# Query and key halves stacked with both high copies side by side, by one repeating cast

### What is the reference?

```python
# layer 0, attention (L = 128 tokens, 16 heads of 16)
qn = q / jnp.maximum(jnp.linalg.norm(q, axis=-1, keepdims=True), 1e-12) * sm
kn = k / jnp.maximum(jnp.linalg.norm(k, axis=-1, keepdims=True), 1e-12)
scores = jnp.einsum('bhqd,bhkd->bhqk', qn, kn) + attn_bias
p = jax.nn.softmax(scores, axis=-1)
...
x = x + attn(_ln(x) * (scale1 + 1.0) + shift1) * gamma1
h = _gelu_tanh((_ln(x) * (scale2 + 1.0) + shift2) @ Wfc1.T + bfc1)
x = x + (h @ Wfc2.T + bfc2) * gamma2
# layer 1, attention (16 query heads, 4 key heads)
q = q * cos + _rotate_half(q) * sin
k = k * cos + _rotate_half(k) * sin
scores = jnp.einsum('bhtd,bhsd->bhts', q, k_exp) / jnp.sqrt(HEAD_DIM)
scores = jnp.where(mask[None, None], -jnp.inf, scores)
attn = jax.nn.softmax(scores, axis=-1)
return x + attn_times_v @ Wo.T
```

### What does the change do?

The stack becomes one flat row of 16-column pieces. A query's 64 columns are now high, high, low and the piece of the maxima's columns; a key's slot begins 16 columns earlier in the row and holds low, high, high and the constant's piece, so that in the row the two high copies of every head, query or key, are pieces 0 and 1 of each 64. The three products are the same, in another order. ScalarE's one cast of each attention reads its input twice (a broadcast axis) and writes both copies; VectorE's four copies and their semaphore are gone. The two terms of tmpC are added by scalar_tensor_tensor in place of tensor_tensor. The loop over six middle turns is written out, the waits for a free bank are kept in a list while the program is built, and step names lose their parity arguments; the order of steps on the engines is the same otherwise.

```diff
-        stkA = sb("stkA", [128, 2, H, 64], F16)
+        stkA = sb("stkA", [128, 2 * H * 64], F16)
...
-        stkC = sb("stkC", [128, H + KV, 64], F16)
+        stkC = sb("stkC", [128, (H + KV) * 64], F16)
...
-        def turns(eng, body, before_loop=None):
-            for t in range(PEEL):
-                body(t, t % 2)
-            if before_loop:
-                before_loop()
-            with eng.Fori(PEEL, LOOP_END - 1, 2) as t:
-                body(t, PEEL % 2)
-                body(t + 1, (PEEL + 1) % 2)
-            for t in range(LOOP_END, LAST):
-                body(t, t % 2)
+        def turns(body):
+
+            for t in range(LAST):
+                body(t)
...
+        def slots(stk, first, count):
+
+            start = first * 64 - (16 if first >= H else 0)
+            return stk[:, start:start + count * 64]
+
+        def part(stk, first, count, k):
+
+            return slots(stk, first, count).rearrange("p (h k d) -> p h k d", k=4, d=16)[:, :, k, :]
...
-                pool.tensor_tensor(stkA[:, k, :, 16 + 16 * k:32 + 16 * k],
-                                   tmpA[:].rearrange("p (k h d) -> p k h d", k=2, d=D)[:, k], stkA[:, k, :, 0:16],
+                pool.tensor_tensor(part(stkA, H * k, H, 2 - 2 * k),
+                                   tmpA[:].rearrange("p (k h d) -> p k h d", k=2, d=D)[:, k], part(stkA, H * k, H, 1),
                                    ALU.subtract).then_inc(sems["A", "lo"], 1)
...
-                act.copy(stkA[:, :, :, 0:16].rearrange("p k h w -> p (k h) w"), heads16(tmpA[:])
+                act.copy(stkA[:].rearrange("p (h k d) -> p h k d", k=4, d=16)[:, :, 0:2, :],
+                         heads16(tmpA[:]).unsqueeze(2).broadcast_to([128, 2 * H, 2, D])
                          ).then_inc(sems["A", "hi"], 1)
...
-                act.copy(stkC[:, :, 0:16], heads16(tmpC[:])).then_inc(sems["C", "hi"], 1)
+                act.copy(stkC[:].rearrange("p (h k d) -> p h k d", k=4, d=16)[:, :, 0:2, :],
+                         heads16(tmpC[:]).unsqueeze(2).broadcast_to([128, H + KV, 2, D])).then_inc(sems["C", "hi"], 1)
...
-            def dup_A(b):
-
-                dve.wait_ge(sems["A", "hi"], b + 1)
-                dve.tensor_copy(stkA[:, 0, :, 32:48], stkA[:, 0, :, 0:16]).then_inc(sems["A", "dup"], 1)
-                dve.tensor_copy(stkA[:, 1, :, 16:32], stkA[:, 1, :, 0:16]).then_inc(sems["A", "dup"], 1)
...
-                dve.tensor_tensor(tmpC[:], rot1[:], rot2[:], ALU.add).then_inc(sems["C", "tmp"], 1)
-
-            def dup_C(b):
-                dve.wait_ge(sems["C", "hi"], b + 1)
-                dve.tensor_copy(stkC[:, 0:H, 32:48], stkC[:, 0:H, 0:16]).then_inc(sems["C", "dup"], 1)
-                dve.tensor_copy(stkC[:, H:, 16:32], stkC[:, H:, 0:16]).then_inc(sems["C", "dup"], 1)
+                dve.scalar_tensor_tensor(tmpC[:], rot1[:], 1.0, rot2[:], ALU.mult, ALU.add).then_inc(sems["C", "tmp"], 1)
...
                 pe.wait_ge(sems["A", "lo"], 2 * (b + 1))
-                pe.wait_ge(sems["A", "dup"], 2 * (b + 1))
-                bank_free(pe, "tr", turn)
+                take("tr", {"A": b})
                 for kq in range(2):
                     for t in range(8):
                         ins = pe.transpose(S[1][:, kq, t * 64:(t + 1) * 64].bitcast(F16),
-                                           stkA[:, kq, 2 * t:2 * t + 2, :].rearrange("p h w -> p (h w)"), idh[:])
+                                           slots(stkA, H * kq + 2 * t, 2), idh[:])
```

More of the change, by code:

```diff
@@ L203, in wait @@
         def wait(eng, s, n):
-            if isinstance(n, int) and n <= 0:
+            if n <= 0:
                 return
             eng.wait_ge(s, n)
-        USES = {
[7 rows of a table removed]
[L219 to L223, removed]
-        }
@@ L225, in block_pair @@
[L225 to L240, removed]
@@ L242, in stages @@
-        def stages(turn):
-            return [s for s, k in OFF.items() if not isinstance(turn, int) or 0 <= turn - k < NB]
-        def turns(eng, body, before_loop=None):
-            for t in range(PEEL):
-                body(t, t % 2)
-            if before_loop:
-                before_loop()
-            with eng.Fori(PEEL, LOOP_END - 1, 2) as t:
-                body(t, PEEL % 2)
-                body(t + 1, (PEEL + 1) % 2)
-            for t in range(LOOP_END, LAST):
-                body(t, t % 2)
+        HOME = {
+            "xt_A": (0, "x32"), "v": (0, "v"), "fc1b": (0, "ub"), "pv_C": (0, "ou"),
+            "ot": (1, "oe"), "o_A": (1, "upd"), "fc1a": (1, "ua"), "qkv": (1, "tmp v"), "tr_k": (1, "evk"),
+            "ut_C": (1, "on"),
+            "fc2": (2, "upd"), "qk": (2, "tmp"), "pv_A": (2, "ou"), "ut_A": (2, "on"),
+            "xt_MC": (3, "x32"), "ct": (3, "cev"), "o_C": (3, "res"), "tr_q": (3, "evq"),
+            "p0": ("S0", "e0"), "s0": ("S0", "m0"),
+            "p1": ("S1", "e1"), "tr": ("S1", "evq"), "s1": ("S1", "m1"),
+        }
@@ L259, in at @@
+        BANK = {use: bank for use, (bank, _) in HOME.items()}
+        def stages(turn):
+            return [s for s, k in OFF.items() if 0 <= turn - k < NB]
+        def turns(body):
+            for t in range(LAST):
+                body(t)
         def at(b):
-            return bass.ds(b, 1) if not isinstance(b, int) else slice(b, b + 1)
+            return slice(b, b + 1)
         def xrow(b):
@@ L336, in turn_sp @@
                                  ).then_inc(y_out, 16)
-            turns(sp, turn_sp)
+            turns(turn_sp)
             sp.wait_ge(y_out, 16 * NB)
@@ L343, in _ @@
         def _(pool):
-            pool.memset(stkA[:, :, :, 48:64], 0.0).then_inc(p_pool, 1)
-            pool.memset(stkC[:, :, 48:64], 0.0).then_inc(p_pool, 1)
+            pool.memset(stkA[:], 0.0).then_inc(p_pool, 1)
+            pool.memset(stkC[:], 0.0).then_inc(p_pool, 1)
             pool.memset(V["A"][:], 1.0).then_inc(p_pool, 1)
@@ L349, in _ @@
             pool.wait_ge(p_pool, 5)
-            pool.memset(stkA[:, 1, :, 48:50], CSCALE).then_inc(p_pool, 1)
-            pool.memset(stkC[:, H:H + KV, 48:50], CSCALE).then_inc(p_pool, 1)
+            pool.memset(part(stkA, H, H, 3)[:, :, 0:2], CSCALE).then_inc(p_pool, 1)
+            pool.memset(part(stkC, H, KV, 3)[:, :, 0:2], CSCALE).then_inc(p_pool, 1)
             def low(stage, b):
@@ L379, in low_parts_A @@
                 pool.wait_ge(sems["A", "hi"], b + 1)
-                pool.tensor_tensor(stkA[:, k, :, 16 + 16 * k:32 + 16 * k],
-                                   tmpA[:].rearrange("p (k h d) -> p k h d", k=2, d=D)[:, k], stkA[:, k, :, 0:16],
+                pool.tensor_tensor(part(stkA, H * k, H, 2 - 2 * k),
+                                   tmpA[:].rearrange("p (k h d) -> p k h d", k=2, d=D)[:, k], part(stkA, H * k, H, 1),
                                    ALU.subtract).then_inc(sems["A", "lo"], 1)
             def low_parts_C(b, k):
-                hs = slice(0, H) if k == 0 else slice(H, H + KV)
+                first, count = ((0, H), (H, KV))[k]
                 pool.wait_ge(sems["C", "hi"], b + 1)
-                pool.tensor_tensor(stkC[:, hs, 16 + 16 * k:32 + 16 * k], heads16(tmpC[:])[:, hs], stkC[:, hs, 0:16],
+                pool.tensor_tensor(part(stkC, first, count, 2 - 2 * k), heads16(tmpC[:])[:, first:first + count],
+                                   part(stkC, first, count, 1),
                                    ALU.subtract).then_inc(sems["C", "lo"], 1)
@@ L393, in low_gelu, with turn_pool @@
                 pool.tensor_tensor(GLo[:], Z[:], GH[:], ALU.subtract).then_inc(sems["M", "glo"], 1)
-            def turn_pool(turn, par):
+            def turn_pool(turn):
                 on_ = stages(turn)
@@ L419, in turn_pool @@
                     low_gelu(b["M1"])
-            turns(pool, turn_pool)
+            turns(turn_pool)
         @block.scalar
@@ L555, in evacuate_A, with evacuate_C @@
                 wait(act, sems["A", "p1"], b - 1)
-                act.copy(qk["A"][:, par, :].bitcast(U32), S[1][:].rearrange("p a b -> p (a b)").bitcast(U32)
+                act.copy(qk["A"][:, b % 2, :].bitcast(U32), S[1][:].rearrange("p a b -> p (a b)").bitcast(U32)
                          ).then_inc(sems["A", "evq"], 1)
-            def evacuate_C(b, par, what):
+            def evacuate_C(b, what):
                 act.wait_ge(sems["C", "tr"], b + 1)
@@ L567, in evacuate_C, with turn_act @@
                     act.copy(dst[:, H * 32:], G[:, BANK["tr_k"], 0:KV * 32].bitcast(U32)).then_inc(sems["C", "evk"], 1)
-            def turn_act(turn, par):
+            def turn_act(turn):
                 on_ = stages(turn)
@@ L602, in turn_act @@
                 if "A1" in on_:
[L603 removed]
+                    values_A(b["A1"])
                 if "M1" in on_:
@@ L640, in _ @@
             act.wait_ge(p_dve, ADA1)
-            turns(act, turn_act)
+            turns(turn_act)
         @block.vector
@@ L827, in head_scales @@
                 wait(dve, sems["A", "tmp"], b)
```

(161 more changed lines are left out.)

65 lines of the change are left out of this document (29 added, 36 removed), and 7 rows, old and new, of the table USES.

### What did one profiled run look like?

The page is one execution under the profiler, slowest core; times in us unless marked ns, Lnnn a source line. Parts: engine busy times, 40 slices in busy tenths (PEclk is TensorE's granted clock), DMA queues, the critical chain, the costliest instruction groups (busy, mean ns, idle before and its releaser), DMA issues. The chain is left out here.

```text
span 491.2 us, 12103 instructions
## 1 busy us (share of the span) xinstructions
PE 382.6 (78%) x4109; PEld 264.7 (54%) x4109; DVE 348.9 (71%) x974; ACT 305.7 (62%) x643; POOL 153.5 (31%) x203
## 2 busy tenths in 40 slices
PE   0277464768787979898898989898989889778655
PEld 0252333446565656666665757576666657455432
DVE  2626759575568697988879797979797876776441
ACT  1012344555757687877879797979797786773332
POOL 2001111133425253444352525344353325322100
PEclk9997677759597999999999999999999999988577
DMA  7931010101010100101010100101010100000000
GB/s 228 372 119 28 22 44 2 45 1 43 1 47 1 45 1 4 55 4 56 4 54 11 44 31 24 53 1 53 3 56 5 55 16 23 33 13 1 13 13 21
DMA packets 14710, 20.21 MB, mean 41 GB/s; under 512 B 3204, under 2 KB 9512, under 8 KB 14408
## 3 DMA queue, kind: packets, MB, share of 16 engines
q1 hardware_dynamic: 12582, 17.17, 10.6%
q10 hardware_dynamic: 2082, 2.44, 1.5%
HBM read 17.18 MB, written 2.16 MB: 39 GB/s over the span
## 5 line engine op out<-in xcount | busy, mean ns | idle before, releaser
L509 ACT ACTIVATE p_all<-scores 128x1024 f32<-128x1024 f32 x64 | 65.4, 1066 | 10.4 <-PE scores L1098 10.4
L380 POOL TENSOR_TENSOR stkA<-tmpA,stkA 128x256 f16<-128x256 f32 x32 | 21.4, 688 | 117.8 <-ACT stkA L514 117.8
L393 POOL TENSOR_TENSOR gl<-z,gh 128x1024 f16<-128x1024 f32 x16 | 34.1, 2131 | 62.3 <-ACT gh L544 58.4
L528 ACT ACTIVATE u<-general,b_fc 128x128 f32<-128x128 f32 x128 | 36.8, 384 | 11.4 <-PE general L1158 11.4
L887 DVE TENSOR_REDUCE mx_A<-scores 128x8 f32<-128x1024 f32 x32 | 37.7, 1220 | 2.8 <-PE scores L1085 1.3
L496 ACT ACTIVATE sq<-general 128x512 f32<-128x512 f32 x16 | 9.6, 597 | 47.4 <-PE general L1173 47.4
L887 DVE TENSOR_REDUCE mx_C<-scores 128x8 f32<-128x1024 f32 x32 | 37.6, 1216 | 0.4 <-PE scores L1085 0.3
L1145 PE MATMUL general<-w_fc2h,gh 128*128 128x256 f16 x128 | 37.0, 289 | 0.9 <-POOL gl L393 0.8
L1145 PE MATMUL general<-w_fc2h,gl 128*128 128x256 f16 x128 | 36.6, 286 | 0.0
L1145 PE MATMUL general<-w_fc2l,gh 128*128 128x256 f16 x128 | 36.5, 285 | 0.0
L1158 PE MATMUL general<-xh_M,w_fc1h 128*128 128x128 f16 x256 | 35.3, 220 | 1.3 <-POOL xl_M L358 0.7
(11 more groups left out here) (202 smaller groups left out, 1145.7 us busy)
## 6 DMA issues: line engine op xcount, KB each, us to landing
gb_A<-gamma_rows SPq DMA_DIRECT2D x16, 256.0 KB, 3.3
gb_M<-gamma_rows SPq DMA_DIRECT2D x16, 256.0 KB, 3.5
raw_fc<-in_wfc SPq DMA_DIRECT2D x2, 1024.0 KB, 9.0
out<-x_res SPq DMA_DIRECT2D x16, 128.0 KB, 1.7
x_res<-in_x SPq DMA_DIRECT2D x1, 1792.0 KB, 15.9
p_all<-in_wada SPq DMA_DIRECT2D x4, 256.0 KB, 8.3
p_all<-in_wada SPq DMA_DIRECT2D x2, 512.0 KB, 9.0
raw_qkv<-in_wqkv ACTq DMA_DIRECT2D x1, 768.0 KB, 8.6
```

Of the source, the lines that this page charges most:

```text
L380: pool.tensor_tensor(stkA[:, k, :, 16 + 16 * k:32 + 16 * k], tmpA[:].rearrange("p (k h d) -> p k h d", k=2, d=D)[:, k], stkA[:, k, :, 0:16 ...
L393: pool.tensor_tensor(GLo[:], Z[:], GH[:], ALU.subtract).then_inc(sems["M", "glo"], 1)
L509: act.activation(P[stage][:, k], S[k][:], ACT.Exp).then_inc(sems[stage, f"e{k}"], 1)
L528: ins = act.activation(U[:, k, :], G[:, BANK["fc1" + ab], (k % 4) * 128:(k % 4 + 1) * 128], ACT.Identity, bias=b_fc1[:, k:k + 1], scale=1. ...
```

### How fast was the old version?

| what | value |
|---|---|
| time, median of 3 runs | 497.24 us (495.31 to 498.27) |
| the profiled execution's own time, and its span | 493.04 us, 491.2 us |
| busy: TensorE, VectorE, ScalarE, GpSimd | 382.6, 348.9, 305.7, 153.5 us |
| one full turn (cast L514 at 286.37 us to the next at 309.48 us) | 23.11 us |
| from 280 to 330 us, 50 us, busy: TensorE, VectorE, ScalarE, GpSimd | 45.72, 42.37, 40.71, 19.78 us |
| stretches of one looped and of one written-out turn (L514 to L514) | 23.11 and 23.02 us |

### What did the forecast say?

The prediction took ScalarE's nearly gapless path to bound a full turn, with TensorE waiting at the edges. It summed 497.24 + 0.6 - 2 + 1.4, close to 497.2, and predicted 497.0 us, range 492.5 to 501.0.

### What happened to the run time?

Slower: a run takes 1.0% more time than it did.

The change made the kernel slower by about 1%: 500.81 us (499.73 to 503.81, median of 7 runs) against 495.31 us (492.71 to 498.27, 7 runs), a ratio of 1.0104 with a 95% interval of 1.0071 to 1.0137. The forecast was 497.0 us, no change.

The account below looks back on a forecast made before the run.

Parts of the forecast that it names:

- early turns gain 2 us: First turns: VectorE's 0.69 us idle for the cast and its copies go, 0.3 to 1 us gained in four turns.
- Full turns: ScalarE's casts grow 0.73 us, tanh's 0.68 us wait closes: about +0.05 us a turn, +0.6 us over eleven.
- the way to a slower kernel: Tanh's wait closes in part, half the casts' 0.73 us stays in 16 turns: about 5.8 us, 503 us.
- GpSimd was to subtract undisturbed: Full turns: GpSimd subtracts without copies beside it, so TensorE's transposes of C start at about the same time.
- Last turns: GpSimd waits for the cast directly; the longer one costs 0.32 us in four or five turns, +1.4 us.
- The rival, longer casts: Follow-ups' other explanation: casts of 1.05 us for 0.62 us on ScalarE's path every turn; no chance given.

### Why was the prediction wrong?

**Main cause.** In the second and third turn VectorE has one-off work besides the attention: it splits the MLP weights into float16 halves. Its copies into the stack had held it back, by waiting for the cast and by their own time, until the second of GpSimd's two subtractions for the stack's low halves had begun (at 57.81 us, the split at 57.85 us). Without the copies VectorE splits while GpSimd subtracts, the subtractions take 3.34 us instead of 1.33 us, and everything behind them waits: the two turns grew by 6.21 us together (42.01 to 48.22 us), more than the 5.5 us between the medians. Two runs show it from both sides. With the copies of these two turns and the waits for them left out of the kernel before, and nothing else changed, the two turns took 48.25 us and the kernel 504.72 us, part of it scatter of its start. With VectorE made to wait for the subtractions in the changed kernel, they took 43.33 us and the kernel 497.24 us, 1.0030 of the kernel before.

**The step that failed: early turns gain 2 us.** The prediction read VectorE's 0.69 us of waiting for the cast, and the copies behind it, as pure loss, and put 0.3 to 1 us a turn on the credit side. What came next on VectorE, a split that reads two tiles from the same memory as GpSimd, was seen, but only as work that could begin sooner; what it would meet there was not asked. In place of -2 us over four turns the profile shows +6.2 us in two of them. The trace of before had signs of it: two copies of one size took 0.23 and 0.70 us, the second beside a subtraction, and the first half of the split took 1.71 us behind the second subtraction, where a later run, in which it ran alone, has 1.23 us. Even without the collision the sooner start could have bought little, since the maxima after the split wait for the scores, and the scores for the subtraction: in the kernel before the scores began at 61.48 us, only 0.44 us ahead of the maxima. In the kernel after VectorE stood idle 4.23 us at that point.

**Full turns: nearly the right size.** The prediction set 0.73 us of longer casts on ScalarE against a wait of 0.68 us that would close, and got +0.05 us a turn. The casts grew by 0.78 us, the tanh's wait did close, and the turn is 23.19 us for 23.11 us; seven of them take 162.55 us for 161.67 us, 0.13 us a turn. So the way to a slower kernel that the prediction named, a wait that closes only in part and a time of 503 us, did not come about; the measured 500.81 us came by another way. One part of the argument was wrong without consequence: GpSimd was to subtract undisturbed. For the second attention that held (0.94 us for 1.36 us), but the first's pair takes 2.02 us for 1.34 us, since the gelu's cubic term moved onto it; TensorE's wait there, 1.48 us for 0.37 us by its weight loads in a full turn, is made up further on, as at the transposes of the sums, which wait 0.16 us for 0.61 us.

**Last turns: the sign was wrong.** There GpSimd waits for the cast directly, and the longer cast was to cost 1.4 us. The stretch from the last cast of the first attention to the last of the second, five turns, took 88.25 us instead of 90.36 us. 1.8 us of that are in one turn, whose granted clock was 1.00 instead of 0.81; the turns on both sides of it differ by 0.24 us or less. Its gain goes with the new stack, for which VectorE copies nothing, and not with the length of the casts: the turn took 17.85 us at 0.81 in the run on the kernel before, which kept the second attention's copies, and in the changed kernel 16.13 us at 0.96 with the split held back and 16.05 us at 1.00 with the casts cut back to one copy. The prediction's sum had no term for what the missing copies give back there. The cost that it did count was smaller: up to the last cast but one the stretch took 73.80 us, and 73.12 us with the casts cut back. That the earlier stack is what keeps TensorE from the lower clock is argued, not tested by a run.

**The rival, longer casts.** The other suspect was the casts, which write twice as much on ScalarE in every turn. With them cut back to one copy the two early turns stayed at 24.03 and 24.38 us, so the casts are not the main cause. Seven full turns came down from 162.55 to 161.55 us, and the kernel to 499.13 us: a smaller cost of the change, of the order of 1 to 2 us. It is also the likeliest part of the 0.3% that stay when the split is held back: there the two early turns are still 1.32 us and seven full turns 0.96 us longer than before, and the last turns shorter; that remainder was not taken apart further.

### What carries over to other kernels?

A wait or a small copy can be the thing that keeps two engines out of each other's way. Before taking work off an engine, look at which long operation moves up into the gap, whether it and a neighbour's operation have slowed each other anywhere in the trace, and who waits for the neighbour. One-off work such as splitting weights is best put where the engine beside it has nothing on the path; here a wait for GpSimd's result, 2.48 us of idle VectorE in each of two turns, made these turns 4.9 us shorter.

### What did the runs show of the hardware?

In these traces VectorE and GpSimd block each other by whole instructions, and the one that began first finishes first. In the kernel before the second subtraction began at 57.81 us and the first half of the split (tensor_scalar, float32 to float16) at 57.85 us: the subtraction took its usual 0.67 us, and the split 1.71 us instead of the 1.23 us that it takes alone. In the changed kernel the first subtraction began at 59.14 us and the two-input split operation (scalar_tensor_tensor, float32 and float16 from on-chip memory) at 59.15 us: the first subtraction took 0.67 us again, the split 2.80 us instead of the 2.29 us that it takes alone, and the second subtraction, begun at 59.77 us behind the waiting split, 2.72 us, about what was left of the split and its own length. So GpSimd, with two short operations back to back, lost its turn between them. In the kernel with the copies left out the first half of the split began ahead of the first subtraction and delayed it as well (0.93 us). The Trainium skill, page "SBUF — State Buffer", section "Who interferes with whom", says that VectorE's operations with two inputs from SBUF contend with GpSimd operations that read it, that the pair of ports that the two engines share is an exclusive lock, and, of VectorE's two-port modes, that whoever issues first holds the pair for the whole instruction and the other blocks. The traces agree, with the numbers above.

The loss was larger than the delay. The maxima came 2.69 us later within the second turn, and the turn was 3.07 us longer. TensorE had stood idle 2.47 us before the transposes, and the turn's granted clock was 0.57 where it had been 0.75, a mean of its two levels, 1.2 and 2.4 GHz: more of the turn's products ran at the lower one, and the same 106 were busy 13.53 us instead of 12.13 us. That wait alone does not explain it: with the split held back TensorE waited only 0.43 us there, and the turn's clock was 0.58. At the other end a turn of the same 106 products took 13.54 us of TensorE at a clock of 0.81 and 10.95 us at 1.00.
